# Two quantised attentions: two separate pipelines with a context preparation between them, against one pipeline over both

**Trace summary.** The page is one execution under the profiler, slowest core; times in us unless marked ns, Lnnn a source line. Parts: engine busy times, 40 slices in busy tenths (PEclk is TensorE's granted clock), DMA queues, the critical chain, the costliest instruction groups (busy, mean ns, idle before and its releaser), DMA issues. The chain is left out here.

```text
span 1992.6 us, 76551 instructions
## 1 busy us (share of the span) xinstructions
PE 1818.8 (91%) x30742; PEld 1385.4 (70%) x30742; DVE 1270.3 (64%) x3256; ACT 1238.1 (62%) x2186; POOL 857.1 (43%) x1831
## 2 busy tenths in 40 slices
PE   0899999967999999699979997999999997999997
PEld 0477777753777777466657775788887675888886
DVE  5599999864688886655447775565664001567665
ACT  0498898853687887332347774566665432677776
POOL 1588888724688886311012222222221221234333
PEclk9999999975799998699979998899999997999999
DMA  6000000000000000000000000000000000011111
GB/s 209 10 9 11 9 9 12 6 2 9 9 11 12 11 11 8 1 0 0 1 1 3 3 3 2 12 13 12 10 11 9 1 0 4 12 26 28 23 28 32
DMA packets 81791, 29.03 MB, mean 15 GB/s; under 512 B 64944, under 2 KB 77296, under 8 KB 81328
## 3 DMA queue, kind: packets, MB, share of 16 engines
q1 hardware_dynamic: 79872, 20.60, 4.7%
q10 hardware_dynamic: 1584, 3.71, 0.5%
HBM read 10.42 MB, written 4.19 MB: 7 GB/s over the span
## 5 line engine op out<-in xcount | busy, mean ns | idle before, releaser
L989 POOL TENSOR_TENSOR cross_kbd<-cross_kT,consts 128x308 f32<-128x308 f32 (+1 forms) x192 | 117.6, 615 | 533.0 <-PE cross_T L747 526.7
L742 PE MATMUL cross_T<-cross_qT,cross_kbd 32*103 32x128 f32 (+1 forms) x4096 | 321.4, 285 | 0.3
L735 PE MATMUL cross_S<-cross_kbd,cross_qT 32*128 32x308 f32 (+1 forms) x1536 | 278.6, 439 | 6.3 <-DVE cross_mx L1030 4.9
L742 PEld LDWEIGHTS cross_T<-cross_qT,cross_kbd 32*103 32x103 f32 (+1 forms) x4096 | 237.5, 160 | 1.9 <-ACT cross_mT L873 0.8
L1052 DVE TENSOR_REDUCE cross_mx<-cross_S 128x8 f32<-128x616 f32 (+1 forms) x192 | 132.8, 691 | 138.3 <-PE cross_S L735 138.3
L735 PEld LDWEIGHTS cross_S<-cross_kbd,cross_qT 32*128 32x128 f32 x1536 | 119.4, 188 | 117.6 <-issue 112.0
L1030 DVE TENSOR_REDUCE cross_mx<-cross_S 128x8 f32<-128x616 f32 (+1 forms) x192 | 132.3, 689 | 87.8 <-PE cross_S L735 84.8
L779 PE MATMUL cross_O<-cross_E,cross_vz 103*32 103x128 f32 (+1 forms) x5120 | 183.8, 280 | 2.6 <-DVE cross_o L1066 2.6
L1208 PE MATMUL L_ff_H<-L_ff_hT,L_ff_w 128*128 128x512 f32 x384 | 173.6, 602 | 0.0
L860 ACT ACTIVATE cross_E<-cross_T 103x768 f32<-103x768 f32 (+1 forms) x192 | 141.3, 736 | 41.5 <-PE cross_T L747 37.1
L368 ACT ACTIVATE self_E<-self_T,qc 128x1024 f32<-128x1024 f32 x128 | 135.6, 1110 | 38.5 <-PE self_T L220 38.5
(11 more groups left out here) (237 smaller groups left out, 4698.2 us busy)
## 6 DMA issues: line engine op xcount, KB each, us to landing
out<-cross_z SPq DMA_DIRECT2D x15, 256.0 KB, 2.4
cross_vz<-cross_vf SPq DMA_DIRECT2D x64, 38.5 KB
self_kbd<-self_kT SPq DMA_DIRECT2D x64, 32.0 KB, 1.8
cross_kbd<-cross_kT SPq DMA_DIRECT2D x64, 19.2 KB, 1.8
mats<-in_mats ACTq DMA_DIRECT2D x1, 1216.0 KB, 8.7
cross_vz<-cross_vf SPq DMA_DIRECT2D x32, 26.0 KB
cross_vz<-cross_vf SPq DMA_DIRECT2D x32, 25.5 KB
L_ff_w<-in_L_ff_w ACTq DMA_DIRECT2D x3, 256.0 KB, 15.5
```

Source lines behind the costliest of these rows:

```text
L735: last = nc.tensor.matmul(S[:, g, 0:COLS], q_of(b, j), k_of(b, j), start=True, stop=True)
L742: nc.tensor.matmul(ST[u][0:RT, g, t * N:(t + 1) * N], k_of(b, j)[:, c0:c0 + RT], q_of(b, j), start=(t == 0), stop=False, skip_group_check= ...
```

**Starting point.**

| what | before |
|---|---|
| median of 3 runs (lowest to highest) | 1987.95 us (1978.24 to 1992.52) |
| the profiled execution: its time / its span | 1994.59 / 1992.6 us |
| busy: PE / DVE / ACT / POOL | 91% / 64% / 62% / 43% of the span |
| granted clock, whole span | 0.935 |
| 0 to 50 us (load): granted clock, DMA share | 1.00, 0.67 |
| 150 to 400 us (self): granted clock; PE, DVE, ACT, POOL busy | 0.99; 241, 231, 221, 207 of 250 us |
| 400 to 426 us (end of self): granted clock | 0.76 |
| 426 to 479 us (norm, context, refill): granted clock; PE busy | 0.63; 30 of 53 us |
| 479 to 540 us (cross begins): granted clock | 0.61 |
| 540 to 740 us (cross): granted clock; PE, DVE, ACT, POOL busy | 1.00; 200, 164, 161, 165 of 200 us |
| first updates of x in the cross stage | 510.1, 516.8, 523.8 us |

**Computes.**

```python
def _fq(x, delta, zp, n_bits):
    xq = jnp.clip(round(x / delta) + zp, 0.0, 2.0 ** n_bits - 1.0)
    return (xq - zp) * delta

def _attn(x, ctx, wq, wk, wv, wo, bo, dq, dk, dv, dw):      # 16 heads of 8 channels
    q, k, v = heads(x @ wq), heads(ctx @ wk), heads(ctx @ wv)
    sim = jnp.einsum('bhid,bhjd->bhij', _fq(q, dq, 128.0, 8), _fq(k, dk, 128.0, 8)) * SCALE
    attn = jax.nn.softmax(sim, axis=-1)
    out = jnp.einsum('bhij,bhjd->bhid', _fq(attn, dw, 0.0, 8), _fq(v, dv, 128.0, 8))
    return merge(out) @ wo + bo

h1 = _ln(x, ln1_g, ln1_b)
x = _attn(h1, h1, ...) + x          # self: 128 keys
h2 = _ln(x, ln2_g, ln2_b)
x = _attn(h2, context, ...) + x     # cross: 77 keys
...                                 # feed forward, then L1, L2, L3 with the raw or the normalised context
```

**Modification.**

- One function, `quant_attentions`, runs one pipeline over 128 items: item b is sequence b % 64 of stage b // 64. The statistics of the first 32 sequences are turned into deviations at iteration 40, those of the others at iteration 72, with ScalarE's logarithm and exponential in place of its square root.
- The work of `prepare_context` is in `load`, with x brought in quarters and the context behind the first; the normalising is shared between ScalarE and GpSimd.
- `kbd` holds each sequence's keys contiguously in both stages, and so do the rounded keys.
- Clearings and the selector copies stand inside the pipeline; GpSimd clears three key buffers again ahead of the cross items.
- GpSimd adds the bias to x behind the parts of the maximum, not ahead of the logarithm's parts.

```diff
-def quant_attention(nc, T, c):
+def quant_attentions(nc, T, stages):
...
-    T0, T1 = -11, B + 6
+    NI, NGRP = 2 * B, B // 2
+    T0, T1 = -11, NI + 6
+    CHAINS = ((40, 0, 32), (72, 32, 64))
...
         def k_rows(b, j):
-            rows = kbd[KR * j:KR * j + KR, b // 4 % SLOTS, :, :]
-            if own:
-                return rows.rearrange("p i (s m) -> p i s m", s=4)[:, :, b % 4, :]
-            return rows.rearrange("p i (m s) -> p i m s", s=4)[:, :, :, b % 4]
+            cols = of(b).COLS
+            return kbd[KR * j:KR * j + KR, b // 4 % SLOTS, (b % 4) * cols:(b % 4 + 1) * cols]
 
         def k_chunk(b, j, ch):
...
-            at = 4 * chunks[ch] + b % 4
-            return rows.rearrange("p i x -> p (i x)")[:, at:at + 4 * (RT - 1) + 1:4]
+            c = of(b)
+            return k_rows(b, j)[:, c.chunks[ch]:c.chunks[ch] + c.RT]
...
# scalar: mean and deviation inside the pipeline
+                for i, (at, first, end) in enumerate(CHAINS):
+                    if t == at + 1:
+                        act.wait_ge(*s_var.at(i + 1))
+                        nc.scalar.activation(var[:, B + first:B + end], var[:, B + first:B + end],
+                                             ACT.Ln).then_inc(*s_lnv.up())
+                        act.wait_ge(*s_lnv.at(i + 1))
+                        act.wait_ge(*s_xn.at(end))
+                        nc.scalar.activation(rstd[:, first:end], var[:, B + first:B + end], ACT.Exp,
+                                             scale=-0.5).then_inc(*s_rs.up())
...
# sync
                 for i in range(HPG):
-                    sp.dma_start(kbd[i:125 + i:4, s, i, :], kT[i:125 + i:4, g % 2, :]).then_inc(*s_kbd[s].up(16))
+                    spread = kbd[i:125 + i:4, s, 0:4 * c.COLS].rearrange("p (r x) -> p r x", r=4)
+                    sp.dma_start(spread[:, :, i * c.M:(i + 1) * c.M],
+                                 kT[i:125 + i:4, g % 2, 0:4 * c.M].rearrange("p (r m) -> p r m", r=4)
+                                 ).then_inc(*s_kbd[s].up(16))
...
# gpsimd
-            nc.gpsimd.memset(vz[:, :, :, :], 0.0).then_inc(*s_vclear.up())
-            nc.gpsimd.memset(less[:, :], -HALF_ONE).then_inc(*s_vclear.up())
             pool.wait_ge(*s_shift.at(1))
             for t in range(T0, T1):
+                if t in (-7, 2):
+                    nc.gpsimd.memset(vz[t > 0][:, :, :, :].rearrange("p s r x -> p (s r x)").bitcast(F32),
+                                     0.0).then_inc(*s_vclear.up())
+                if t == 1:
+                    nc.gpsimd.memset(less[:, :], -HALF_ONE).then_inc(*s_vclear.up())
+                if (g := group_at(t, -7)) is not None and g + SLOTS >= NGRP // 2 and g < NGRP // 2:
+                    pool.wait_ge(*s_R2.at(8 * (g + 1)))
+                    nc.gpsimd.memset(kbd[:, g % SLOTS, 0:4 * stages[1].COLS], 0.0).then_inc(*s_zero.up())
...
-                b = t + 2
-                if inside(b) and b % 2 == 0:
-                    xs = X[:, b * D:(b + 2) * D].rearrange("p (k d) -> p k d", k=2)
...                                              (behind the parts of the maximum)
+                b = t + 2
+                if inside(b) and b % 2 == 0:
+                    xs = X[:, (b % B) * D:(b % B + 2) * D].rearrange("p (k d) -> p k d", k=2)
...
# vector
-                    if own:
-                        out, src = to[:, 0:4 * M], P[:, 0:4 * M]
-                    else:
-                        out = to[:, 0:4 * M].rearrange("p (m s) -> p s m", s=4)
-                        src = P[:, 0:4 * M].rearrange("p (s m) -> p s m", s=4)
-                    nc.vector.tensor_scalar(out, src, ROUND, ROUND, ALU.add, ALU.subtract).then_inc(*s_rnd.up())
+                    nc.vector.tensor_scalar(to[:, 0:4 * M], P[:, 0:4 * M], ROUND, ROUND, ALU.add,
+                                            ALU.subtract).then_inc(*s_rnd.up())
...
+                for i, (at, first, end) in enumerate(CHAINS):
+                    if t == at:
+                        dve.wait_ge(*s_st.at(s_st.total - s_st.base))
+                        variances(first, end)
+                    if t == at + 2:
+                        dve.wait_ge(*s_rs.at(i + 1))
+                        dve.wait_ge(*s_xn.at(end))
+                        shifts(first, end)
...
 def load(nc, T, x, ctx, packed):
...
# sync
             for n in range(XC):                                              # XC = 4, was 2
+                sp.dma_start(X[:, n * q * D:(n + 1) * q * D].rearrange("p (b d) -> p b d", d=D),
+                             x[n * q:(n + 1) * q, :, :].rearrange("b t d -> t b d")).then_inc(s_x[n], 16)
+                if n == 0:
+                    sp.dma_start(cN[:, 0:CT - 1, :], cflat[0:(CT - 1) * 128, :].rearrange("(t p) d -> p t d", p=128))\
+                        .then_inc(s_ctx, 16)
+                    sp.dma_start(cN[0:CREST, CT - 1, :], cflat[(CT - 1) * 128:FLAT, :]).then_inc(s_ctx, 16)
...
# scalar
+            for j in range(JOBS):
+                a, b = job_cols(j)
+                act.wait_ge(s_t, j + 1)
+                nc.scalar.activation(T['ctxT'][:, a:b], PT[j % NB][:, 0:b - a], ACT.Copy).then_inc(s_e, 1)
+            deviation(0, cvar[:, CT:2 * CT], crs[:, :])
+            act.wait_ge(s_sh, 1)
+            for j in range(JOBS + 1):
+                if j < JOBS:
+                    for t in tiles(j)[0:2]:
+                        last = nc.scalar.activation(cN[:, t, :], cN[:, t, :], ACT.Identity, scale=crs[:, t:t + 1],
+                                                    bias=csh[:, t:t + 1])
+                    last.then_inc(s_na, 1)
+                if j > 0:
+                    a, b = job_cols(j - 1)
+                    act.wait_ge(s_t, JOBS + 1 + j)
+                    nc.scalar.activation(T['chT'][:, a:b], PT[(JOBS + j - 1) % NB][:, 0:b - a],
+                                         ACT.Copy).then_inc(s_e, 1)
+            deviation(1, var[:, B:2 * B], rstd[:, :])
...
# vector: x_stats(0), weights, then
+            for t in range(CT):
+                last = nc.vector.bn_stats(cst[:, t * 6:(t + 1) * 6], cN[:, t, :])
+            last.then_inc(s_st, 1)
+            variances(cst[:, :], cme[:, :], cvar[:, 0:CT], cvar[:, CT:2 * CT], 2)
...
+            for n in range(1, XC):
+                x_stats(n)
+            variances(stats[:, :], mean[:, :], var[:, 0:B], var[:, B:2 * B], 7 + XC)
+            dve.wait_ge(s_later, 16 * len(LATER))
...
 def program(nc, x, ctx, packed, out):
...
-        norm_stats(nc, T, "norm1")
-        quant_attention(nc, T, Quant("self0", N, 'L0q1', None, ...
-        norm_stats(nc, T, "norm2")
-        prepare_context(nc, T)
-        quant_attention(nc, T, Quant("cross0", MC, 'L0q2', T['ctxT'], ...
+        quant_attentions(nc, T, (
+            Quant(T, N, 'L0q1', None, ...
+            Quant(T, MC, 'L0q2', T['ctxT'], ...
```

More of the change, by code:

```diff
@@ L112, in quant_attention @@
         qT = sb("qT", [128, SLOTS, 4, N], BF16)
-        kT = sb("kT", [128, 2, 4 * M], BF16)
-        kbd = sb("kbd", [128, SLOTS, HPG, 4 * M], BF16)
+        kT = sb("kT", [128, 2, 4 * N], BF16)
+        kbd = sb("kbd", [128, SLOTS, 4 * HPG * N], BF16)
         vn = sb("vn", [128, SLOTS, 4, D], BF16)
-        vz = sb("vz", [128, SLOTS, 4, VW], BF16)
+        vz = [sb(f"vz{i}", [128, SLOTS, 4, c.VW], BF16) for i, c in enumerate(stages)]
         mx = sb("mx", [128, 6, NG, HPG])
@@ L130, in quant_attention @@
         oT = sb("oT", [128, 2, N])
-        sel1 = sb("sel1", [128, NCH, RT], BF16)
-        sel2 = sb("sel2", [128, NCH, RT], BF16)
+        sel1 = [sb(f"sel1_{i}", [128, c.NCH, c.RT], BF16) for i, c in enumerate(stages)]
+        sel2 = [sb(f"sel2_{i}", [128, c.NCH, c.RT], BF16) for i, c in enumerate(stages)]
         S = ps("S", [128, 2, BANK])
@@ L145, in quant_attention @@
         s_vz = [sem(f"v_spread{i}") for i in range(SLOTS)]
+        s_vzc = [sem(f"v_spread_by_dma{i}") for i in range(SLOTS)]
+        s_zero = sem("k_zeroed")
+        s_st, s_var, s_lnv, s_rs = sem("stats_found"), sem("variances"), sem("log_of_variances"), sem("deviations")
         s_S, s_mx, s_hi, s_mp = sem("scores"), sem("max_found"), sem("max_high_parts"), sem("max_parts")
@@ L156, in inside, with stage, of, of_group @@
         def inside(b):
-            return 0 <= b < B
+            return 0 <= b < NI
+        def stage(b):
+            return b // B
+        def of(b):
+            return stages[b // B]
+        def of_group(g):
+            return stages[4 * g // B]
         def mixed(n):
-            return 0 <= n < B + 3
+            return 0 <= n < NI + 3
         def group_at(t, first):
             g = (t + first) // 4
-            return g if (t + first) % 4 == 0 and 0 <= g < B // 4 else None
+            return g if (t + first) % 4 == 0 and 0 <= g < NGRP else None
         def x_group(t):
@@ L179, in rounded_slot, with rows_of, chain_before, v_spread @@
             return ((t + 6) // 4 + (t + 6) % 4) % 2
+        def rows_of(b):
+            return X[:, (b % B) * D:(b % B + 1) * D]
```

(84 more changed lines are left out.)

353 lines of the change are left out of this document (161 added, 192 removed).

**Estimate beforehand.** TensorE was taken to set the cross stage's pace and VectorE the self stage's. The terms -79 - 5 + 8 - 6 + 5 - 29 - 2 = -108 us gave 1880 us, range 1848 to 1918.

**Outcome.** Run time went down by 2.9%.

| | before | changed | changed, run again |
|---|---|---|---|
| median | 1990.24 us | 1930.26 us | 1932.04 us |
| lowest to highest | 1978.24 to 1993.00 | 1919.11 to 1936.78 | 1922.86 to 1940.73 |
| ratio to before, 95% interval | | 0.9705 [0.965, 0.976] | 0.9701 [0.9652, 0.9751] |
| span of the profiled execution | 1992.6 us | 1917.3 us | 1933.3 us |

What follows compares the result with a forecast made beforehand.

Steps and rivals of the forecast that it cites:

- the keys' gain: Cross stage: contiguous keys make TensorE's loads cheaper (92 ns against 181 ns), 0.45 us an iteration, 29 us in all.
- the rest of its sum: Load's later end +8 us, value-buffer clearing moved -6 us, clearings, variance chains and logarithms inside the pipeline +5 us.
- The joint: Between self and cross stages: joining removes about 79 us of the 84.3 us gap and some 5 us of low clock.
- The 5 us behind the gap: Behind the gap between the stages: the stretch at a low granted clock goes too, some 5 us.
- The later bias addition: Self stage, held by VectorE: the later bias addition gives 0 to 5 us, say 2.
- The self stage was forecast as unmoved: Self stage: VectorE, 92% busy, holds it and does the same work; only the later bias addition gives 2 us.
- The load was priced nearly right: Ahead of the first stage: context statistics and normalising move the load's end from near 41.5 to 49 us, +8 us.
- Clearing the value buffer: Ahead of the first stage: the 6.5 us clearing goes behind the first normalisation, -6 us.
- Clearings and chains: Inside the pipeline: clearings, two variance chains and logarithms add 5 us.
- The slow clock for the whole cross stage: Rival: low clock through all 64 cross iterations adds 130 us, ending at 2010 us; chance of slower 0.02.

**Why the prediction was wrong: the keys' gain was taken by GpSimd, and the drain's own speed was overlooked.**

The forecast was 1880 us, 108 us below before; the measured time is 1930 us, 60 us below (ratio 0.9705 [0.965, 0.976]). The forecast rested on three gains: the gap between the two stages and the slow clock behind it closed (84 us), TensorE's loads of contiguous keys cheaper in the cross stage (29 us), and GpSimd's bias addition moved to a later place (2 us); the rest of its sum added 7 us. The direction and the main mechanism, the closed gap, were right; the size was not.

**The main cause of the outcome is the joined pipeline.** In the kernel before, 84.3 us passed between the last update of x in the self stage and the first in the cross stage: drain, norm, context preparation, refill. In the changed kernel 4.6 us pass. With the cross stage's keys put back to the interleaved layout and only the joined pipeline kept (with its load and the later bias addition), the kernel took 1932.7 us, 0.9718 of before: practically all of the gain.

**The joint was put at -84 us; it gave -68 to -71 us.** From the eighth update of x before the seam (where cross items follow self items; an item is one sequence of one stage) to the eighth behind it the kernel before takes 156.3 us, the changed one 85.2 and 87.8 us in two traces. The gap itself closed as forecast, from 84.3 to 4.6 us. The step that failed counted only the gap and overlooked the drain, whose items had come faster than the pace inside the stage. The last seven steps of the old self stage came 4.0 us apart, while no new items were fed in; in the joined pipeline, where cross items are fed in, they come 5.5 us apart. That is 28.2 against 38.2 us, 10 us that the gap's length does not show. The 5 us behind the gap did not come either: the first eight cross items took 43.7 us before and 42.5 and 45.1 us now; they carry the second variance chain and 10 and 17 us of half clock. In a joined kernel that kept full clock there (contiguous keys undone, bias additions left out) they took 39.7 us.

**Behind the seam the keys were to give 0.45 us an item, 29 us in all; they gave nothing.** This is the step that failed most. Its first half held: TensorE did set the pace of the cross stage, at 19.13 to 19.14 us for four items in all three kernels with keys 4 elements apart, even in the one without any bias addition. Its size was high: the most that any run showed was 0.31 us an item, with the bias additions left out (17.88 against 19.14 us for four), and TensorE was 97.5% busy there. The load was priced at the self stage's 92 ns, but with 103 columns it takes 121 ns also when contiguous (it was 181), so 24 loads save 1.4 us of the 2.1 us named. The Trainium skill, "TensorE: Matmul & The Clock Gate", section "Weight-path perf modes", has the fast weight load on when the number of weights is 128 and their type is not fp32. The 92 ns of the 128-column loads in the self stage against the 121 ns of 103 columns fit that. What it missed altogether is the limit right behind, GpSimd, which it did not name; at 82% busy (165 of 200 us) it looked free. In fact its 41 instructions in four items stand head to tail with gaps of about 0.1 us, and in the kernel before it waited for ScalarE for only 0.76 of 19.13 us. With the contiguous keys and the bias addition in its old place four items took 18.60 us: 0.53 us gained, 0.13 us an item, where 0.45 was forecast. The later bias addition took that back, to 19.11 us. With the bias additions left out of the changed kernel, four items fell to 17.88 us at once.

**The later bias addition was to give 2 us; it costs.** In the changed kernel with the addition put back to its old place, four cross items take 18.60 us and not 19.11; that is 5.1 us over 40 items, nearly all that the keys gave with GpSimd's work as it is. Over the whole kernel the difference was 14 us (1916.5 against 1930.3), with intervals that touch. GpSimd's busy time for four items is 16.0 us in the old order and 16.4 in the new one, and in the new one it waits 0.2 us for ScalarE's logarithm where it waited for nothing in the old; together these are the 0.51 us. Part of the longer busy time can be seen: the addition that started just behind VectorE's rounding of probabilities took 1.11 us, the one that did not meet it took 0.72 us. VectorE's timeline in the changed kernel beside the two additions, at 611.10 to 612.21 and at 621.24 to 621.96 us:

```profile
611.08 0.55 DVE L576 TENSOR_SCALAR quant_pr<-quant_p 103x768 f16<-103x768 f32 x1
...
620.65 0.55 DVE L576 TENSOR_SCALAR quant_pr<-quant_p 103x768 f16<-103x768 f32 x1
```

The two lengths alternate from 496 to 687 us. At 696.31 us the addition started first, and then it was short and VectorE's rounding long, 1.01 us and not 0.55:

```profile
696.31 0.72 POOL L541 TENSOR_TENSOR x<-x,rows 128x256 f32<-128x256 f32 x1
```

```profile
696.44 1.01 DVE L576 TENSOR_SCALAR quant_pr<-quant_p 103x768 f16<-103x768 f32 x1
```

The Trainium skill, "SBUF — State Buffer", section "SBUF: two separate sides", has the two engines take one pair of ports by an exclusive lock when VectorE is in a mode that uses both ports: whichever starts first holds it, and the other is blocked. Both cases fit that in kind; the added time, 0.39 us, is less than the 0.53 us for which the two ran together, and no run isolates it. In the old order other instructions of GpSimd are longer (its clipping of q took 0.9 us and not 0.6), so the net 0.3 us is not split further.

**The self stage was forecast as unmoved, and was:** 21.2 us for four items in every kernel. The reason given, that VectorE holds it, is not shown: from 150 to 250 us VectorE's busy time fell from 94.3 us in the kernel before to 90.7 us in the changed one at the same pace, and TensorE was busy 97.8 and 98.3 us there.

**The load was priced nearly right.** Its end was put at 49 us and came at 50.8; the first update moved from 99.2 to 101.6 us, +2.4 where +2 was said. Clearing the value buffer behind the first normalisation and not ahead of it paid for the rest. The clock was not foreseen: half clock was granted from 37 to 82 us, over the end of the load and the fill behind it, where before the clock was full. It cost nothing that can be seen: from the end of the load to the first update 50.8 us passed, against 57.7 us before, of which the clearing was 6.5.

**Clearings and chains were put at +5 us:** the first variance chain costs 3.8 us (67.4 against 63.6 us for twelve items); the second lies in the seam's figure.

**The slow clock for the whole cross stage, the rival named, did not come:** 1.00 was granted from 560 to 700 us in every kernel. But half clock at the end of the stage, 27 us in one trace and 61 in another of the same kernel, moves the time by 10 us, of the size of the terms that were argued over.

**What to carry to other kernels.**

Before a gain is booked on the engine that is full, look at the second one in its timeline, not in its busy share: GpSimd's queue of short dependent instructions was full at 85 to 86%. The room that it leaves is the sum of its waits for other engines (0.76 us in four items before the change), not what its busy share leaves. Here two limits lay 0.03 us apart by chance, and one run that lightens the second too (17.88 us) shows what the one that only lightens the first (19.11 us) hides. When two pipelines are joined, count from a point well inside the first to one well inside the second, since the drain had its own speed and is lost with the gap. And look for where a small gain lies before it is put down to an edit: contiguous keys and the later bias addition in the two separate pipelines made the whole 13.5 us shorter, but in the trace the time lay in a stretch where full clock came back 47 us earlier, and the keys' loads were no cheaper at half clock.

**What the runs showed of the hardware that was not expected.**

- Elements 4 apart in bf16 are not free for TensorE at full clock: a load of 103 columns takes 181 ns against 121 ns contiguous, a matmul over 308 such columns 426 ns against 299 ns. At half clock the two layouts cost about the same: 181 and 187 ns a load, 433 and 434 ns a matmul. The Trainium skill, "SBUF — State Buffer", section "Door 1: The DMA port swizzle" (on the lines of SBUF), puts the free range at steps of up to 8 elements of bf16; at full clock the measurement says otherwise, and it decides here.
- Two traces of one kernel differ by 16 us in 1920 (1917.3 and 1933.3 us), 10 of them in one stretch of half clock of unequal length (27 and 61 us) at the end of the cross stage. From 707 to 767 us TensorE was busy 41.7 of 60 us in the second.
- GpSimd's addition of 128x256 elements took 0.72 us clear of VectorE's rounding of 103x768 elements and 1.11 us when it started just behind it; when it started first, it took 0.72 us and the rounding 1.01 us and not 0.55.
